# Softmax over heads: eight exponentials with accumulated sums in place of one exponential between a subtraction and a sum

**Profile.** One profiled execution on the slowest core, in us unless ns is written; L12 is line 12 of the kernel. 1 busy time (PEld: TensorE's weight loads), 2 busy tenths in 40 slices (PEclk: granted clock), 3 DMA queues, 4 the chain that ended last, 5 costly groups with the idle time before them and its releaser, 6 DMA issues.

```text
span 1667.0 us, 22448 instructions
## 1 busy us (share of the span) xinstructions
PE 1274.9 (76%) x7576; PEld 976.2 (59%) x7576; DVE 1077.3 (65%) x3378; ACT 633.8 (38%) x1400; POOL 662.4 (40%) x880
## 2 busy tenths in 40 slices
PE   5778777868887787768797787776978766777578
PEld 5656565656575565547566665655746544555466
DVE  1478888852368887873347788886236888877331
ACT  0244444422335444532324454442233444444211
POOL 1145555531125555541204555554122545545310
PEclk8889999877569999986758999997766898788676
DMA  9301000000020001000002100000000000000000
GB/s 379 138 24 36 30 30 30 1 1 7 1 93 30 30 30 39 21 1 1 7 1 94 54 35 30 30 1 1 1 7 7 1 1 1 1 1 1 1 7 7
DMA packets 13993, 50.34 MB, mean 30 GB/s; under 512 B 1975, under 2 KB 8376, under 8 KB 9144
## 3 DMA queue, kind: packets, MB, share of 16 engines
q1 hardware_dynamic: 11960, 42.85, 7.3%
q10 hardware_dynamic: 1920, 6.05, 0.9%
HBM read 46.77 MB, written 2.13 MB: 29 GB/s over the span
## 4 chain that ended last, share of the span: by engine, by line
PE 39%; DVE 32%; POOL 18%; ACT 5%; issue 4%; DMA 1%; POOLq 0%; SPq 0%; DVEq 0%; ACTq 0%
POOL rs L517 6%; PE ring L1245 6%; PE S L1161 6%; PE ring L1258 5%; DVE st L788 4%; DVE A L821 3%; PE ring L1345 3%; DVE sm L813 3%; DVE P L849 3%; DVE mx L846 3%; PE pp L1099 3%; PE ring L1356 3%; POOL xn L584 2%; DVE LC L892 2%; POOL xn L586 2%
## 5 line engine op out<-in xcount | busy, mean ns | idle before, releaser
L542 POOL TENSOR_TENSOR P<-P,sm 128x520 f32<-128x520 f32 x128 | 137.2, 1072 | 388.9 <-DVE sm L815 388.9
L1161 PE MATMUL S<-kX,qT 128*64 128x260 f32 x1024 | 182.7, 470 | 75.1 <-ACT kX L651 53.1
L1245 PE MATMUL ring<-zT,w1s 128*128 128x264 f32 (+1 forms) x512 | 174.1, 496 | 71.1 <-DVE LC L897 70.0
L514 POOL TENSOR_SCALAR rs<-mv 128x5 f32<-128x5 f32 x112 | 23.2, 207 | 462.0 <-DVE mv L793 459.8
L1245 PEld LDWEIGHTS ring<-zT,w1s 128*128 128x128 f32 x512 | 119.5, 247 | 121.7 <-DVE LC L897 81.3
L1099 PE MATMUL pp<-wpm,pix 128*128 128x128 f32 x1152 | 157.9, 294 | 14.0 <-DMA pixr<-x_rest 12.5
L1099 PEld LDWEIGHTS pp<-wpm,pix 128*128 128x128 f32 x1152 | 149.5, 207 | 25.0 <-issue 20.0
L704 ACT ACTIVATE hT<-ring,vec 128x256 f32<-128x256 f32 (+1 forms) x256 | 117.6, 477 | 107.3 <-PE ring L1245 105.2
L1258 PE MATMUL ring<-w2s,hT 128*128 128x128 f32 (+1 forms) x1280 | 152.1, 276 | 0.0
L1161 PEld LDWEIGHTS S<-kX,qT 128*64 128x64 f32 x1024 | 81.4, 161 | 116.2 <-issue 95.8
L1258 PEld LDWEIGHTS ring<-w2s,hT 128*128 128x128 f32 (+1 forms) x1280 | 141.2, 174 | 12.0 <-issue 1.1
(11 more groups left out here) (168 smaller groups left out, 2409.1 us busy)
## 6 DMA issues: line engine op xcount, KB each, us to landing
pix<-x_main SPq DMA_DIRECT2D x32, 1152.0 KB, 5.0
out<-nn SPq DMA_DIRECT2D x16, 128.0 KB
row<-rows ACTq DMA_DIRECT2D x1, 1536.0 KB, 9.7
wpm<-wp_main SPq DMA_DIRECT2D x1, 1152.0 KB
w1s<-w ACTq DMA_DIRECT2D x1, 1024.0 KB, 17.6
w2s<-w ACTq DMA_DIRECT2D x1, 1024.0 KB, 21.1
ew1s<-ew ACTq DMA_DIRECT2D x1, 1024.0 KB, 25.1
ew2s<-ew ACTq DMA_DIRECT2D x1, 1024.0 KB, 24.7
```

What stands on the lines that cost most here:

```text
L542: pool.tensor_tensor(P[g][:], P[g][:], sm[g][:].unsqueeze(2).broadcast_to([D, HEADS, SEQ]), ALU.mult).then_inc(p_mul.sem, 1)
L1161: ins = mm(S[T % SBANKS][PATCHES * a:PATCHES * (a + 1), b, 0:4 * SEQ], qT[h][:, PATCHES * i:PATCHES * (i + 1)], kX[h][:, i, 4 * b:4 * b + ...
L1245: mm(ps[:, 0:width(j)], w1s[:, l, D * f:D * (f + 1)], zT[h][:, cols(j)], start=True, stop=True).then_inc(J.filled, 1)
```

**Timings so far.**

- median of 3 runs: 1671.39 us (1667.61 to 1672.98)
- profiled execution: 1668.83 us, span 1667.0 us
- busy: TensorE, VectorE, ScalarE, GpSimd: 1274.9, 1077.3, 633.8, 662.4 us
- chain that ended last: PE 39%, DVE 32%, POOL 18%, ACT 5%
- granted TensorE clock: 0.823 of full speed, mean

**Task.**

```python
logits = jnp.einsum('bhqd,bhkd->bhqk', q, k) * inv_sqrt_hd
A = jax.nn.softmax(logits, axis=-1).mean(axis=1)
A = jnp.where(triu & (A != 0), -jnp.inf, A)
W = jax.nn.softmax(A + pos[None], axis=-1)
sa = jnp.einsum('bqk,bke->bqe', W, x)
x = _ln(x + sa, g1[d], bt1[d])
x = _ln(x, g2[d], bt2[d])
h = jax.nn.relu(jnp.einsum('ble,fe->blf', x, W1[d]) + b1[d])
```

**Patch.** VectorE computes the negated maxima only. ScalarE takes one exponential per head straight from PSUM, with the negated maximum as bias, and accumulates the sum of the head's 65 columns in the same instruction. VectorE's subtraction and sum go, its reciprocal stays. A buffer `S` is now free when ScalarE has taken the exponentials. `P` is written by ScalarE first, so ScalarE waits until the heads of the tile that had the buffer before are added.

```diff
-        s_sub = signal("s_sub", TILES, early=SBANKS)
         p_exp = signal("p_exp", TILES)
-        p_sum = signal("p_sum", TILES)
...
-                    act.wait_ge(s_sub.sem, s_sub.at(it, n, t + 1))
-                    act.activation(P[g][:], P[g][:], ACT.Exp).then_inc(p_exp.sem, 1)
+                    act.wait_ge(s_max.sem, s_max.at(it, n, t + 1))
+                    if it * UNITS * TILES + n * TILES + t >= XB:
+                        act.wait_ge(a_in.sem, a_in.at(it, n, t + 1 - XB))
+                    for k in range(HEADS):
+                        i = act.activation(P[g][:, k, :], S[(n * TILES + t) % SBANKS][:, k // 4, SEQ * (k % 4):SEQ * (k % 4 + 1)],
+                                           ACT.Exp, bias=mx[g][:, k:k + 1], accum_out=sm[g][:, k:k + 1])
+                    i.then_inc(p_exp.sem, 1)
...
                 dve.wait_ge(p_exp.sem, p_exp.at(it, n, t + 1))
-                dve.tensor_reduce(sm[g][:], P[g][:], X, ALU.add).then_inc(p_sum.sem, 1)
-                dve.wait_ge(p_sum.sem, p_sum.at(it, n, t + 1))
                 dve.reciprocal(sm[g][:], sm[g][:]).then_inc(p_rec.sem, 1)
...
-                    dve.tensor_reduce(mx[g][:].rearrange("p (b h) -> p b h", b=2), s4, X, ALU.max
+                    dve.tensor_reduce(mx[g][:].rearrange("p (b h) -> p b h", b=2), s4, X, ALU.max, negate=True
                                       ).then_inc(s_max.sem, 1)
-                    dve.wait_ge(s_max.sem, s_max.at(it, n, t + 1))
-                    dve.tensor_tensor(P[g][:].rearrange("p (b h) k -> p b h k", b=2), s4,
-                                      mx[g][:].rearrange("p (b h) -> p b h", b=2).unsqueeze(3)
-                                      .broadcast_to([D, 2, 4, SEQ]), ALU.subtract).then_inc(s_sub.sem, 1)
...
-                    pe.wait_ge(s_sub.sem, s_sub.at(it, n, t - 1))
+                    if it + n + t // SBANKS > 0:
+                        pe.wait_ge(p_exp.sem, p_exp.at(it, n, t + 1 - SBANKS))
```

More of the change, by code:

```diff
@@ L768, in _ @@
             for i in range(SBANKS):
-                dve.memset(sc[i][:], 0.0).then_inc(s_sub.sem, 1)
+                dve.memset(sc[i][:], 0.0)
             dve.wait_ge(wp_in.sem, 16 * N_WP)
```

**Predicted.** VectorE was taken to bound the layer slots; 8 to 28 us gained over 28 slots, less 3 to 6 us in the turns, made about 14 us less: 1657 us, between 1628 and 1692 us.

**After the run.** The edit cost 1.2% of the run time.

The changed kernel takes 1692.74 us (median of 4 runs, 1687.38 to 1694.25); the kernel before, run beside it, 1669.5 us (1667.43 to 1672.98). The ratio is 1.012, 95% interval 1.0089 to 1.0151: slower by about 23 us by the medians.

The account below looks back on a forecast made before the run.

Parts of the forecast that it names:

- Price of a tile: ScalarE's exponentials: 0.29 us per head, 2.4 us per tile; ScalarE gains about 1.75 us per tile, 225 us in all.
- Relief of VectorE: Layer slots: 177 us leave VectorE, about 3.3 us off a slot's path, class row about 1 us later; net 0.3 to 1.0.
- The path beside the softmax: ScalarE in layer slots, running feed-forward evacuations in order: the last tile's exponential ends roughly when it does now; no size given.
- The turns: Three turns with the expert stage: the longer first exponential delays the gate's exponential, a loss of 3 to 6 us together.
- The other side: Rival in 28 slots: ScalarE becomes the chain, 1 us more per slot exposed beyond the gain, about 1695 us; slower: 0.28.

**Why the prediction was wrong.**

The forecast was a gain of 14 us (1657 us); 1692.74 us was measured, a loss of 23 us.

The main cause: the last tile's eight exponentials hold ScalarE for 2.48 us where one took 0.63, and they stand in its order between the evacuations of the first and of the second half of the feed-forward layer's first product. TensorE fills the PSUM banks that are free and then stands until ScalarE drains one: 1.97 us in each of 28 layer slots, 55.2 us in the waits of the changed kernel, and at most 0.13 us there before. With the last tile alone put back to the old way the wait was 0.11 us and the kernel took 1622.79 us, 43.5 us below the kernel before; with the third tile alone put back the wait was 1.98 us and the kernel took 1698.85 us. So it is the place of the work on ScalarE, and not its amount, that made the change slower. (The two runs also differ in where the returning subtraction stands on VectorE; but with nothing returned, and only the evacuations put ahead of the exponentials, the wait was zero too.)

Below, out is the feed-forward layer's second product (40 matmuls in the trace), a slot runs from the end of one out to the end of the next, and the means are over the 24 layer slots that follow another one.

- **Price of a tile (right).** The prediction took 0.29 us per head and 2.4 us per tile from the class row's exponential, and 225 us more work for ScalarE in all. The rows show 0.29 us between heads, 2.48 us for a tile, and ScalarE busy 853.0 us after 633.8, so 219 us more.
- **Relief of VectorE (right).** It said that some 177 us leave VectorE and that later first exponentials hold the class row up by about 1 us. VectorE went from 1077.3 to 908.1 us busy. The class row's exponential starts 0.60 us later after the end of out (20.32 us for 19.72), and even so the class row's last instruction comes 1.24 us earlier, or 0.89 where the slots compared hold no low clock. The second softmax's exponential starts 0.86 us earlier (34.27 us for 35.13), within the 0.3 to 1.0 us per slot that were forecast. The way to that figure was loose: the instructions listed as gone add up to 3.46 us by their rows and not 3.3, and from there, less about 1 us, no term leads to 0.3 to 1.0.
- **The path beside the softmax (the step that failed).** The prediction said that VectorE bounds the slot and that the last tile's exponential "ends roughly when it does now", and took that for the end of the account. The sentence held: counted from the end of out, that exponential ended at 30.26 us before and at 30.48 after. But the prediction priced only what the softmax needs of that instruction, and not what stands behind it on ScalarE. It named the feed-forward evacuations in ScalarE's order and gave them no price. Before, one exponential of 0.63 us slipped between two of them with hardly a gap on TensorE; with eight, the four evacuations behind wait for 2.48 us, and TensorE with them. That term stood at zero and measured +1.97 us per slot. Out now ends 3.12 us after the start of the second softmax's exponential, where it was 1.28 us, and sets the length of the slot. A slot of the kernel before showed this neighbourhood in the chain that ended last, ahead of the last tile's sum (start us, us, instruction):

```profile
293.04 2.09 PE ring L1245 x4
295.15 0.47 ACT hT L704
295.62 0.54 ACT P L658
296.18 0.71 DVE sm L813
```

- **Clock (not in the sum).** After the idle stretch the granted clock falls to 0.5 within out in 18 of the 24 slots, and out takes 5.78 us in the mean against 4.74. With the gap filled by matmuls that nobody needs, out took 4.70 us and the kernel 1671.94 us, so in the changed kernel by itself the low clock there costs about 1.1 us per slot. But the kernel before had its own low stretch, in the feed-forward matmuls after a wait of 2.6 us for the class row, in 17 of the 24 slots: without the new wait, class row to out went from 4.15 to 5.31 - 1.97 = 3.34 us. If all of this is the clock, it costs 1.04 - 0.81 = 0.23 us per slot between the two kernels in these two places. Slots without any low clock say the same, though they are few: 34.51 us before (six slots) and 35.46 with the gap filled (two), where out starts as late as in the changed kernel. That is 0.95 us more, near the 0.98 between the means. So by this account the clock isn't what made the change slower than the kernel before.
- **The sum.** Per slot -1.24 + 1.97 - 0.81 + 1.04 = +0.96 us, against 0.98 measured; 28 times about 27 us, and the layer slots of the two profiled executions differ by 23.2 us of 24.3. The layer slots of the last iteration, without patch products, hardly differ, though the wait stands in them too; out runs at full clock in five of the six compared there (4.70 us).
- **The turns.** The forecast had 3 to 6 us of loss in the three turns with the expert stage; together they are 0.4 us longer. One by one they differ by -0.7, -3.3 and +4.4 us, so one execution each doesn't settle this term.
- **The other side.** The rival that it named, that ScalarE becomes the chain with 1 us per slot exposed beyond the gain, at about 1695 us, came in size: 0.98 us per slot and 1692.74 us. (1695 counts 28 us from the profiled span of 1667.0 us; from the median it would be 1699.) In form it was narrower: ScalarE's share of the chain that ended last rose from 5% to 11%, by one link of 2.48 us per slot, and TensorE's from 39% to 47%.

Undoing the order instead doesn't help: with the evacuations ahead of the last exponentials TensorE's wait was zero and the kernel took 1701.03 us, because the second softmax then waited: the chain that ended last runs through the 2.48 us of exponentials into it.

**What to carry over.**

When work moves to an engine with spare time, walk through its list of instructions and ask of every long piece who waits for what stands behind it; the end of the piece itself is not enough. The share of busy time (38% to 50% here) says nothing on that. A fusion may be worth having on three tiles out of four: left off the last tile it gained 2.7% (ratio 0.9695 to 0.9766), in full it lost 1.2% (1.0089 to 1.0151). But only some 14 us of the 43.5 gained are there at full clock (34.51 to 34.00 us per slot, an estimate over 28 slots); the rest goes with the clock, which fell within the feed-forward matmuls of the kernel before and mostly elsewhere with the last tile put back. So look at the granted clock before a gain is put down to the work that was saved.

**What the hardware showed that was not expected.**

A wait on TensorE of 1.97 us cost more than itself: the 40 matmuls behind it took up to 6.33 us in place of 4.70, at a granted clock of 0.74 in the stretch, and eight useless matmuls in the gap (1.95 us of work) made the kernel some 21 us faster. In the kernel before, the 2.1 to 2.6 us that TensorE waits for the class row went with low clock in the matmuls behind in 17 of 24 slots, and with full clock in the other 7 (12 matmuls in 4.60 us in one slot, in 3.31 in another), so the length of a wait alone does not settle it. Eight ACTIVATE with their accumulator reads took 2.48 us over 520 columns in PSUM, where one over 520 columns in SBUF took 0.63 us.
